# Early constants, paced loads, five buffers of P and six turns of P on TensorE in the first block

**Profiler page.** One profiled execution on the slowest core, in us unless ns is written; L12 is line 12 of the kernel. 1 busy time (PEld: TensorE's weight loads), 2 busy tenths in 40 slices (PEclk: granted clock), 3 DMA queues, 4 the chain that ended last, 5 costly groups with the idle time before them and its releaser, 6 DMA issues.

```text
span 402.7 us, 8525 instructions; the slowest of 8 cores (399.5 to 402.7 us)
## 1 busy us (share of the span) xinstructions
PE 353.9 (88%) x2790; PEld 168.2 (42%) x2790; DVE 240.8 (60%) x428; ACT 190.8 (47%) x375; POOL 204.3 (51%) x158
## 2 busy tenths in 40 slices
PE   3695089962999989999999999999999999999985
PEld 3454054420444434444444444444544444445432
DVE  3984038621677776455776767547745455477375
ACT  2784035223449105765771035666750565653480
POOL 2999005407623953768527305595364335950184
PEclk9899679995899999999999999999999999999999
DMA  6999999999212711214177602232362302314156
GB/s 195 296 157 146 145 149 124 106 206 261 55 26 43 117 26 28 55 40 80 39 135 151 188 2 41 52 66 42 68 170 40 126 19 55 78 29 171 55 79 234
DMA packets 77147, 41.22 MB, mean 102 GB/s; under 512 B 60336, under 2 KB 72880, under 8 KB 77104
## 3 DMA queue, kind: packets, MB, share of 16 engines
q1 hardware_dynamic: 63680, 28.98, 31.4%
q0 software_dynamic: 13424, 11.70, 21.0%
HBM read 26.16 MB, written 8.39 MB: 86 GB/s over the span
## 4 chain that ended last, share of the span: by engine, by line
PE 68%; DMA 12%; POOL 5%; DVE 4%; issue 4%; ACT 3%; SPq 2%; DVEq 0%; ACTq 0%; POOLq 0%
PE D L341 15%; PE D L360 11%; PE D L371 11%; PE D L379 11%; PE D L390 11%; DMA PT<-P 6%; DMA cst<-cst_in 5%; PE SS L408 2%; POOL x_sb L974 2%; SPq L1070 2%; POOL stage L969 1%; ACT junk L600 1%; DVE x_sb L788 1%; PE D L494 1%; PE PVt L454 1%
## 5 line engine op out<-in xcount | busy, mean ns | idle before, releaser
L974 POOL TENSOR_TENSOR x_sb<-x_sb,bias_sb 128x1024 f32<-128x1024 f32 x32 | 75.2, 2351 | 23.8 <-ACT stage L636 20.2
L969 POOL TENSOR_SCALAR stage<-x_sb,negm,rstd 128x1024 bf16<-128x1024 f32 x42 | 50.1, 1193 | 61.9 <-ACT rstd L615 61.6
L989 POOL TENSOR_TENSOR P<-P,smr 128x512 bf16<-128x512 bf16 x32 | 33.4, 1042 | 80.8 <-DVE smr L866 80.8
L371 PE MATMUL D<-ln2t,wqk 128*128 128x512 bf16 x240 | 58.4, 387 | 11.5 <-ACT v_sb L688 11.5
L390 PE MATMUL D<-wv,ln2t 128*128 128x512 bf16 x256 | 60.6, 379 | 0.0
L360 PE MATMUL D<-wo,qT 128*128 128x512 bf16 x256 | 55.9, 379 | 2.1 <-DVE x_sb L788 2.1
L379 PE MATMUL D<-ln2t,wqk 128*128 128x512 bf16 x240 | 57.5, 383 | 0.0
L694 ACT CAST qT<-D 128x512 bf16<-128x512 f32 x32 | 18.5, 578 | 70.0 <-PE D L371 51.6
L875 DVE TENSOR_REDUCE smx<-SS 128x8 f32<-128x512 f32 x32 | 22.1, 692 | 42.3 <-PE SS L408 42.1
L982 POOL TENSOR_TENSOR lnf<-lnf 128x512 bf16<-128x512 bf16 x28 | 32.2, 1153 | 23.0 <-DMA lnf<-stage 22.8
L600 ACT ACTIVATE junk<-x_sb,negm 128x1024 bf16<-128x1024 f32 x32 | 36.8, 1149 | 8.7 <-DVE negm L769 8.7
(11 more groups left out here) (107 smaller groups left out, 457.7 us busy)
## 6 DMA issues: line engine op xcount, KB each, us to landing
y_out<-x_sb SPq DMA_DIRECT2D x16, 512.0 KB, 2.8
x_sb<-x_in SPq DMA_DIRECT2D x10, 512.0 KB, 10.4
wqk<-w_qk POOLq DMA_DIRECT2D x4, 1024.0 KB, 19.4
x_sb<-x_in POOLq DMA_DIRECT2D x6, 512.0 KB, 55.3
wv<-w_v POOLq DMA_DIRECT2D x2, 1024.0 KB, 21.8
wo<-w_out POOLq DMA_DIRECT2D x2, 1024.0 KB, 45.7
bias_sb<-bias_in SPq DMA_DIRECT2D x1, 512.0 KB, 8.4
PT<-P SPq DMA_TRANSPOSE x32, 2.4
```

Source lines behind the costliest of these rows:

```text
L371: mm = te.matmul(bank(d), wqk[:, 0, i, f * 128:f * 128 + 128], ln2t[:, i, :], start=i == 0, stop=i == 7)
L969: g.tensor_scalar(stage[:, k % 3, :], xs(t), negm[:, m:m + 1], rstd[:, m:m + 1], ADD, MULT).then_inc(s_n[which], 1)
L974: g.tensor_tensor(xs(t), xs(t), bias_sb[:], ADD).then_inc(s_b1 if which == "n1" else s_b3, 1)
L989: g.tensor_tensor(p3, p3, smr[:, u % 2].unsqueeze(2).broadcast_to((128, 8, 64)), MULT).then_inc(s_pn, 1)
```

**Timings so far.**

| What | Before |
|---|---|
| Time, median of 3 runs | 404.13 us |
| Time of the profiled execution | 404.23 us |
| Span of its slowest core | 402.7 us |
| TensorE matmul busy | 353.9 us (88%) |
| VectorE busy | 240.8 us (60%) |
| GpSimd busy | 204.3 us (51%) |
| ScalarE busy | 190.8 us (47%) |
| TensorE busy from 40 to 50 us, from 90 to 100 us | 0.00 us, 1.38 us |

**Computes.**

```python
x = x + 0.5 * ffn(layernorm(x))      # complex product: two 512x512 matrices from two factors
x = x + attn(layernorm(x))
x = x + 0.5 * ffn(layernorm(x))

def attn(x):                         # 16 heads of 64, chunks of 64 tokens
    q, k, v = split(x @ W_qkv)
    p = softmax(causal_mask(q @ k.T * SCALE))       # inside each chunk
    out_local = p @ v
    cum_k, cum_v = sums of the chunk means of k and v over the earlier chunks
    cross = sigmoid(q . cum_k * SCALE)
    return (out_local + 0.5 * cross * cum_v) @ W_out
```

**Change tried.**

- The constants `cst` are loaded right behind the first piece of the Q and K weights instead of behind the third.
- `wo` is loaded in four parts, and x tiles 8 to 13 with them, each issued by GpSimd at a unit of the first block instead of ahead of it.
- P has five buffers instead of three, and the ring `lnf` five places instead of six.
- In the first block, units 0 to 5 of P are turned by four TensorE transposes each into `PVt` and copied to `PT` by ScalarE; the other units are turned by DMA as before.
- The first piece of the feed-forward tile at the head of a block's second half is always put in bank 2 of `D`.
- The statistics of the last normalisation of tiles 12 to 14 are made by VectorE from the stored tile instead of by the accumulated sum and ScalarE's squares.

```diff
-RING = 6
+RING = 5
+PBUF = 5
+PT_PE = 6
...
+    if _d[:2] in FFN_A and _d[2] == "r":
+        _at += (2 - _at) % 4
     BANK[_d] = _at % 4
...
+BN3 = (12, 13, 14)
...
-        P = sb("P", [128, 3, 512], BF16)
+        P = sb("P", [128, PBUF, 512], BF16)
...
+        def pt_ps(f):
+            return PVt[:, f % 2 * 512:f % 2 * 512 + 256].bitcast(BF16).rearrange(
+                "p (i t) -> p i t", t=128)
+
+        def pt_count(f, b):
+            return 16 * (b + (f >= PT_PE))
...
             def gates(b):
                 te.wait_ge(s_glh, 4 * b + 4)
+                if b == 0:
+                    te.wait_ge(s_pe, PT_PE)
...
                 for jj in (j, j + 1):
-                    te.wait_ge(s_pt[2 * jj], 16 * (b + 1))
-                    te.wait_ge(s_pt[2 * jj + 1], 16 * (b + 1))
+                    if b == 0 and 2 * jj < PT_PE:
+                        te.wait_ge(s_pe, 2 * jj + 2)
+                    else:
+                        te.wait_ge(s_pt[2 * jj], pt_count(2 * jj, b))
+                        te.wait_ge(s_pt[2 * jj + 1], pt_count(2 * jj + 1, b))
...
+            def turn_p(f):
+                te.wait_ge(s_pn, f + 1)
+                if f >= 2:
+                    te.wait_ge(s_pe, f - 1)
+                for i in range(4):
+                    mm = te.transpose(pt_ps(f)[:, i, :], P[:, f % PBUF, i * 128:i * 128 + 128], idn[:])
+                mm.then_inc(s_pq, 1)
...
                     if f >= 2:
                         v_piece(b, f - 2)
+                    if b == 0 and f >= 2:
+                        turn_p(f - 2)
...
-                    if u >= 3:
-                        sc.wait_ge(s_pt[(f - 3) % 8], 16 * (b + (f >= 3)))
-                    sc.activation(P[:, u % 3, :], SS[:, f % 2 * 512:f % 2 * 512 + 512], AF.Exp,
+                    if u >= PBUF:
+                        if u - PBUF < PT_PE:
+                            sc.wait_ge(s_pq, u - PBUF + 1)
+                        else:
+                            f0 = (f - PBUF) % 8
+                            sc.wait_ge(s_pt[f0], pt_count(f0, b - (f < PBUF)))
+                    sc.activation(P[:, u % PBUF, :], SS[:, f % 2 * 512:f % 2 * 512 + 512], AF.Exp,
...
                     if f >= 2:
                         evict_v(f - 2)
+                    if b == 0 and f >= 2:
+                        sc.wait_ge(s_pq, f - 1)
+                        sc.copy(PT[:, f - 2], pt_ps(f - 2)).then_inc(s_pe, 1)
...
+                if t in BN3:
+                    v.tensor_tensor(xs(t), D[:, b0:b0 + 1024], xs(t), ADD).then_inc(s_add, 1)
+                    v.wait_ge(s_add, ADDED["w", t])
+                    stats("n3", t)
+                else:
...
             load_qk(0)
+            g.dma_start(out=cst[:], in_=cst_in).then_inc(s_cst, 16)
...
             shift_scale("n2", 2)
-            g.dma_start(out=cst[:], in_=cst_in).then_inc(s_cst, 16)
             load_v(1)
             load_qk(3)
-            for i in range(2):
-                o = i * 512
-                g.dma_start(out=wo[:, :, o:o + 512], in_=w_out[:, :, o:o + 512]).then_inc(s_wo, 16)
-            for t in range(8, XSLOTS):
+            def load_x(t):
                 g.dma_start(out=xs(t), in_=x_in[t * 128:t * 128 + 128, :]).then_inc(s_xl[t], 16)
+
+            def load_wo(i):
+                o = i * 256
+                g.dma_start(out=wo[:, :, o:o + 256], in_=w_out[:, :, o:o + 256]).then_inc(s_wo, 16)
...
                     if f >= 1:
                         scale_p(b, f - 1)
+                    if b == 0 and f >= 2:
+                        if f < 6:
+                            load_wo(f - 2)
+                        load_x(f + 6)
...
                 for f in range(8):
-                    if f >= 2:
+                    if f >= 2 and (b > 0 or f - 2 >= PT_PE):
                         turn_p(b, f - 2)
```

More of the change, by code:

```diff
@@ L288, in build_program @@
         s_xp, s_pn = sem("s_xp"), sem("s_pn")
+        s_pq, s_pe = sem("s_pq"), sem("s_pe")
         s_tr = [sem(f"s_tr{t}") for t in range(NT)]
@@ L580, in _ @@
                 if b == 0:
-                    te.wait_ge(s_wo, 32)
+                    te.wait_ge(s_wo, 64)
                 for t in range(4 * b, 4 * b + 4):
@@ L605, in scale_of @@
                 m = column(which, t)
-                if which == "n1":
+                if which == "n1" or (which == "n3" and t in BN3):
                     sc.wait_ge(s_st[which], t + 1)
@@ L807, in add_out @@
                 b0 = BANK["w", t, 0] * 512
-                v.scalar_tensor_tensor(xs(t), D[:, b0:b0 + 1024], 1.0, xs(t), MULT, ADD,
-                                       accum_out=msum[:, 32 + t:33 + t]).then_inc(s_add, 1)
-                mean_of("n3", t)
+                if t in BN3:
[3 more added lines that the diff above has]
+                else:
+                    v.scalar_tensor_tensor(xs(t), D[:, b0:b0 + 1024], 1.0, xs(t), MULT, ADD,
+                                           accum_out=msum[:, 32 + t:33 + t]).then_inc(s_add, 1)
+                    mean_of("n3", t)
             def turned(t):
@@ L856, in soft_end @@
                     u = 8 * b + f
-                    p3 = P[:, u % 3, :].rearrange("p (c k) -> p c k", k=64)
+                    p3 = P[:, u % PBUF, :].rearrange("p (c k) -> p c k", k=64)
                     v.wait_ge(s_exp, u + 1)
@@ L1076, in turn_p @@
                     sync.wait_ge(s_pv, 4 * b - 3 + f // 2)
-                sync.dma_start_transpose(PT[:, f], P[:, u % 3, :]).then_inc(s_pt[f], 16)
+                sync.dma_start_transpose(PT[:, f], P[:, u % PBUF, :]).then_inc(s_pt[f], 16)
             def load(t):
```

**Outcome.** The kernel now needs 2.6% less time.

| What | Before | After |
|---|---|---|
| Time, median | 404.56 us (4 runs) | 393.75 us (4 runs) |
| Ratio to before, 95% interval | | 0.974 (0.971 to 0.978) |
| Time of the profiled execution | 404.23 us | 394.42 us |
| Span of the slowest core | 402.7 us | 392.9 us |
| Spans of all cores | 399.5 to 402.7 us | 382.5 to 392.9 us |

The kernel is faster by 10.8 us, 2.6%. The medians hold all four executions, one of them before of 436.72 us in the chip's slow state; the ratio is of executions in its fast state alone. The mean of the eight spans falls by more, from 401.2 to 388.4 us, but the slowest core sets the time, and the cores now differ by 10.4 us where they differed by 3.2 us.

What follows compares the result with a forecast made beforehand. In the first block, transfers, not TensorE, were taken to set the pace: removing two waits gives 25 us, 379 us at best; 11 us come back, leaving a 14 us gain. Forecast 390 us, range 378 to 400 us.

Steps and rivals of the forecast that it cites:

- two waits of 25 us in all: First block, TensorE: waits for `cst` (12 us credited) and for V's eviction with a slow restart (some 13 us), all on the path.
- The first wait: First block: TensorE idles 13.9 us for `cst`; loading it early was credited 12 us, as the second weight piece follows late.
- The second wait: First block: TensorE idles 11.5 us for ScalarE's late eviction of V; with the restart some 13 us, removed by turning P on TensorE.
- the give-back: First block: GpSimd waits for DMA-turned normalised tiles before scaling P, TensorE waits for it; 11 us taken off the gain.
- slow restart: After the second wait, eight TensorE matmuls take 3.57 us, later 1.73 us; credited with that wait, some 13 us together.
- the credits: Gains credited in the first block: 12 us for the first wait, some 13 us for the second with restart, together 25 us.
- Pacing the loads shortens them: First block: pacing the loads shortens the two or three waits for turned normalised tiles, of some microseconds each; no separate size.
- The rest, counted as nothing: The shorter ring, the bank shift and the last statistics, counted as nothing.

**Why the prediction was right.**

The forecast was 390 us, 378 to 400 us, from two waits of 25 us in all on the path and 11 us of them given back. Measured were 393.75 us, 10.8 us faster.

**The main cause.** TensorE gets the mask and prefix constants 12.5 us sooner (the third Q piece starts at 45.66 us instead of 58.20 us on core 3), and the first block keeps that lead because ScalarE no longer stops for a buffer of P that a transfer among the loads has to free. Neither brings this by itself: with the constants early and nothing else the kernel took 399.4 us, ratio 0.991, and ScalarE's wait for the turns of P grew from 19.8 to 25.9 us on the slowest core of each; the whole change with the constants late had 0.993. Together they had 0.974. Which way the buffers are freed made no clear difference while the loads were paced in the change's order: 0.979 without the turns on TensorE, 0.971 with them and three buffers. With all loads ahead of the block and the weights first it did: early constants and five buffers with all turns of P on DMA had 0.978, and the change with its loads so issued had 0.962, though those two kernels differ in smaller things too.

**The first wait: right in size, by another cause.** I credited 12 us of the 13.9, as the second piece of the weights would land near 44 us and hold TensorE up a little. Unit 2 came 12.5 us sooner, but that piece landed at 42.1 us on core 3 and held nothing up; what remains is a wait of 1.2 us for VectorE's part of the normalised input.

**The second wait and the give-back: right in mechanism, near in size.** The step was that P turned on TensorE frees 11.5 us of waiting and a slow restart, 13 us in all, and that some 11 us come back as GpSimd waits for turned tiles before it scales the next P and TensorE, in order, waits for GpSimd. That is the chain after, on the slowest core: a turn of 17.1 us, GpSimd, the scaling, TensorE idle for 6.0 us, then eight matmuls in 3.4 us. On core 3 the credits come to 25.5 us with the 12.5 us measured for the first wait, and the lead at unit 7 is 12.8 us, so 12.7 us came back by then: five waits for GpSimd of 9.6 us, the transposes ahead of five units with 1.3 us, and the restart, which was credited and did not go away, with 1.7 us.

That this lies near 11 us is in part luck, as no row gave the 11. The turn cost 17.7 us there and not the 24 us of P's turn, one wait was long (6.7 us) and the other four short (0.3 to 1.3 us), where two or three of some microseconds were forecast, and on cores 0 to 2 the lead grew to 17 us and more.

**"Pacing the loads shortens them": wrong.** This was said of the waits for turned tiles. With all loads of the output weights and x ahead of the block again, weights first, the change took 387.1 us, ratio 0.962, and the longest wait for GpSimd fell to 0.9 to 1.6 us from up to 6.7 us. The paced order puts an x tile behind every part of the output weights. Kept paced, but with the weights first, the ratio was 0.964 (0.962 to 0.966) against 0.974 (0.971 to 0.978): so the order costs some 4 us. The second turn of a normalised tile took a mean of 15.3 us over the cores in the change and 11.8 us with the weights first. Whether issuing the loads late costs anything beside that is open; the two comparisons, 0.968 against 0.974 in the mixed order and 0.962 against 0.964 with the weights first, do not separate it from nothing. Where all turns of P stayed on DMA, the second turn of a normalised tile was shorter with the loads paced (a mean of 15.4 us against 21.1 us, in kernels that differ in smaller things too), but the ratio was not better for it: 0.979 against 0.978.

The Trainium skill, "DMA: Bandwidth & Descriptors", section "Queues, rings and completion order", says that each DMA engine serves its queues in turn, packet by packet. The trace agrees in so far as a turn takes longer while loads on another queue are under way: 17.1 us, against a median of 3.1 us over the kernel. Why an x tile, with rows of 4 KB, costs a turn more than a part of `wo`, with rows of 1 KB, was not tried.

**The rest, counted as nothing: 2.4 us short.** Between the output projection of block 0 and block 1, TensorE on core 3 loses 2.4 us of its lead. Before, it waited there 1.83 us for an addition of VectorE and kept its clock; after, it waits 0.36 and 2.04 us for GpSimd's `halves`. Two lines of TensorE on core 3 after, and its clock in that stretch (busy times of the engines, clock, share of the DMA engines, GB/s):

```profile
133.64 1.30 PE L359 MATMUL D<-wr,lnf 128*128 128x512 bf16 x4 [2.04 <-POOL lnf L1028]
134.73 1.91 PE L359 MATMUL D<-ws,lnf 128*128 128x512 bf16 x4
```

```profile
130.00:140.00 10.00, 7.96 (x30) 3.12 (x29) 5.71 (x9) 0.00 (x0) 4.50 (x3) 0.83 0.13 26
```

The granted clock is 0.83 in this stretch, a part of it at 1.2 GHz and the rest at 2.4 GHz, and three pieces take 1.30, 1.91 and 1.64 us instead of 1.03 us each. That lost clock is some 1.7 of the 2.4 us; the rest is 0.6 us more of waiting. Cores 6 and 7 had no such stretch and lost 0.8 us each there. The same piece waits before and after, for VectorE then and for GpSimd now. Why that moved is open. With the constants early and all turns of P on DMA, with or without more buffers, but without the bank shift, no core loses more than 0.4 us there. The change with all turns of P on DMA has the bank shift and gains 0.5 to 1.3 us in this stretch, so the bank shift alone does not bring it.

Of the parts counted as nothing, one more small cost shows: from the output projection of block 2 to that of block 3 every core takes 79.4 us instead of 78.8 us. Early constants with five buffers and the shorter ring, without the bank shift, kept 78.8 us, and the new statistics act only later. That points to the bank shift, which was not run alone.

The sum on core 3 is then 25.5 us of credits, less 12.7 us by unit 7 and 2.4 us behind the output projection, with some 0.5 us won elsewhere: 10.9 us, where 14 us were forecast.

**The slowest core.** I priced one core. The lead at the end is 17.2 us on core 0 (399.7 to 382.5 us) and 9.4 us on core 4 (402.3 to 392.9 us); the metric takes the slowest, and TensorE's waits for GpSimd, which waits for turned tiles, differ between cores from 1.3 to 6.7 us at their longest.

**What to carry to other kernels.**

Two waits for transfers that follow each other are not two separate prices: taking the first away starts the work behind it sooner, into more of the same loads, and most of the gain is lost unless the second wait goes with it. Where small transfers that engines wait for share the DMA engines with bulk loads, the order of the loads can cost more than the moment of their issue (here 1.0%, against a difference that the runs do not separate from nothing), and it has to be tried. Taking one kind of small transfer off their queue can also shorten the other kind: the second turn of a tile took some 21 us with P's turns beside it and 11 us with six of them gone, in kernels that differ in smaller things too. When a wait depends on such sharing, look at all cores, since the slowest one sets the time.

**What the runs showed of the hardware.**

A DMA turn of 256 KB takes a median of 3.1 us over the whole kernel, but several times that while loads are under way. Before, the first turn of a normalised tile in the first block took 25.0 us on core 3, where it stood between turns of P on its queue. On the slowest core of each run the second one took 17.1 us with x tiles loaded between the parts of `wo`, and 11.0 us with all loads ahead and `wo` first. In the change the eight cores, with the same program and the same sizes, differ by 7 us on one and the same turn (10.6 us on core 0, 17.7 us on core 3).

TensorE's clock after a wait is not told by the length of the wait alone. After 1.83 us of idle time before the change it stayed at 2.4 GHz (granted clock 1.00 from 140 to 150 us on core 3); after 2.04 us in the change it fell to 1.2 GHz for a part of the next 10 us on core 3, and not on cores 6 and 7, where the projection and the feed-forward tiles behind it took 24.3 us instead of 26.0 us.
